# Layer 0's last chunk split like the others, and an earlier start for block 1's gathers

### What is the reference?

```python
e = jnp.stack([tbl_0[ids[:, 0]], ..., tbl_38[ids[:, 38]]], axis=1)     # [B, 39, 16]
x0 = xk = e
for idx, (W, b) in enumerate([(w0, b0), (w1, b1), (w2, b2)]):          # 128 maps each
    z = relu(jnp.einsum('bhd,bkd,hks->bsd', x0, xk, W) + b[None, :, None])
    if idx != 2:
        xk, direct_part = z[:, :64, :], z[:, 64:, :]
    else:
        direct_part = z
    direct.append(direct_part)
z = jnp.sum(jnp.concatenate(direct, axis=1), axis=-1)                  # [B, 256]
h = relu(jnp.concatenate([z, dense_ctx], axis=1) @ W_top1 + b_top1)
h = relu(h @ W_top2 + b_top2)
y = h @ W_top3
```

### What does the change do?

The last unit of layer 0 (one chunk, `(L, 6, 1)`) becomes a split unit `(S, 6, 1)`: ScalarE rounds it, GpSimd subtracts, TensorE makes three passes, and its product has a place of its own behind the pair's in `sprod0`. The ring of two now counts four units a tile, `SPREAD` places layer 0's seven chunks anew, and the counts that are waited for follow. The second block's indices are loaded ahead of the first block's stores of x; GpSimd gathers 31 fields of block 1 ahead of tile 1 (14 before), 4 within tile 2's work and 4 behind it (12 and 13 before). The x loads of tile 1 and the refill of its unit 0 go between the early and the late rows of tile 0.

```diff
@@ -49,7 +49,7 @@
 
 
     S, L = True, False
-    UNITS0 = [(S, 0, 2), (S, 2, 2), (S, 4, 2), (L, 6, 1)]
+    UNITS0 = [(S, 0, 2), (S, 2, 2), (S, 4, 2), (S, 6, 1)]
     UNITS2A = [(S, 0, 2), (L, 14, 2), (S, 2, 2), (L, 16, 2), (S, 4, 2), (L, 18, 2)]
     UNITS2B = [(S, 6, 2), (L, 8, 2), (L, 10, 2), (L, 12, 2)]
     UNITS1 = UNITS2A + [(S, 6, 2), (L, 10, 2), (S, 8, 2), (L, 12, 2)]
@@ -62,7 +62,7 @@
 
 
 
-    SPREAD = (2, 3, 4, 6, 7, 11, 11)
+    SPREAD = (2, 3, 4, 5, 7, 8, 10)
     SPREAD_FIRST = (3, 4, 4, 5, 5, 5, 5)
     ORDER = ((2, UNITS2A), (1, UNITS1), (2, UNITS2B))
     P_RING, S_RING = 4, 2
...
         x3 = sb("x3", [P, 2, COLS])
         xroll = sb("xroll", [P, C0, COLS])
         xbc = sb("xbc", [P, 2, C1, COLS])
-        prod0 = sb("prod0", [P, 1, COLS])
-        sprod0 = sb("sprod0", [P, SPLIT_N, COLS])
+        sprod0 = sb("sprod0", [P, SPLIT_N + 1, COLS])
         p0_hi = sb("p0_hi", [P, 2, SPLIT_N, COLS], fp32r)
         p0_lo = sb("p0_lo", [P, 2, SPLIT_N, COLS], fp32r)
         prod = sb("prod", [P, P_RING, PLAIN_N, COLS])
...
-        W0_LOADS = 3 * U0 + 1
+        W0_LOADS = 2 * U0 + 1
         W_LOADS = 2 * sum(len([*pieces(0, SPLIT_CHUNKS[n]), *pieces(SPLIT_CHUNKS[n], C1)]) for n in (1, 2))
-        N0, S0 = len(UNITS0), sum(split for split, *_ in UNITS0)
+        N0, SINGLE = len(UNITS0), len(UNITS0) - 1
         LAST = BLOCKS * TILES - 1
         RING0 = 2
 
         def buf0(t, k):
 
-            return (S0 * t + k) % RING0
-        assert S0 * TILES % RING0 == 0
+            return (N0 * t + k) % RING0
+        assert N0 * TILES % RING0 == 0
 
         def used0(g, k):
 
-
-            return N0 * g + k - 1 if k >= RING0 else N0 * (g - 1) + S0 + k - 1
-
-
+            return N0 * g + k + 1 - RING0
+
+        def product0(k):
+
+            return sprod0[0:R0, SPLIT_N:SPLIT_N + 1, :] if k == SINGLE else sprod0[0:R0, 0:SPLIT_N, :]
+
+        def product0_sem(k):
+
+            return single0_ready if k == SINGLE else sprod0_ready
+
+        def product0_count(g, k):
+
+            return g + 1 if k == SINGLE else SINGLE * g + k + 1
 
         def done(split, g, *pieces):
             return count(split, 1) + g * count(split, 0, 1, 2) + count(split, *pieces)
...
@@ -361,22 +364,23 @@
                                              [[(HALF + 1) * P, HALF], [ROLL * HALF * P, m], [1, P]])
                             sp.dma_start(out[a * HALF:(a + 1) * HALF, c - start:c - start + m, :],
                                          rolled).then_inc(w_in, 16)
+            load_ids(1)
             save_rows(0)
-            load_ids(1)
             sp.wait_ge(xT_saved, XT_SAVES * 16)
             load_x3(0, 0)
             for k in (0, 3, 1, 2):
                 load_unit0(0, 0, k)
             load_early(0, 0)
+            load_x3(0, 1)
+            refill_units0(0, 0, 0, (0,))
             load_late(0, 0)
-            load_x3(0, 1)
-            refill_units0(0, 0, 0, (0, 3, 1, 2))
+            refill_units0(0, 0, 0, (1, 2, 3))
             sp.wait_ge(w_lo_ready, 3)
             load_early(0, 1)
             load_x3(0, 2)
             refill_units0(1, 0, 1, (0, 1))
             load_late(0, 1)
-            refill_units0(1, 0, 1, (3, 2))
+            refill_units0(1, 0, 1, (2, 3))
 
             def step(i, t, fetch, last):
                 g = i * TILES + t
@@ -395,7 +399,7 @@
                 if t == 0 and turn(i) == 0 and not last:
                     save_rows(i + 1)
                 if not (last and t + 3 >= TILES):
-                    refill_units0(g + 2, i, t + 2, (3, 2))
+                    refill_units0(g + 2, i, t + 2, (2, 3))
                 if not (last and t + 2 >= TILES):
                     sp.wait_ge(plain_ready, done(L, g, 0, 1, 2))
                     load_late(i + (t + 2) // TILES, (t + 2) % TILES)
...
@@ -475,35 +479,35 @@
             def layer0(i, t, before_low=None, between=None):
                 g = i * TILES + t
 
-                def multiply(out, k, ready):
+                def multiply(k):
                     _, c, n = UNITS0[k]
                     pool.wait_ge(unit0_in[k], (g + 1) * 16)
-                    nc.gpsimd.tensor_tensor(out[0:R0, 0:n, :],
-                                            x3[0:R0, t % 2, :].unsqueeze(1).to_broadcast([R0, n, COLS]),
-                                            xroll[0:R0, c:c + n, :], ALU.mult).then_inc(ready, 1)
+                    nc.gpsimd.tensor_tensor(product0(k), x3[0:R0, t % 2, :].unsqueeze(1).to_broadcast([R0, n, COLS]),
+                                            xroll[0:R0, c:c + n, :], ALU.mult).then_inc(product0_sem(k), 1)
 
                 def subtract_high(k):
+                    n = UNITS0[k][2]
                     pool.wait_ge(l0_used, used0(g, k))
-                    pool.wait_ge(hi0_ready, S0 * g + k + 1)
-                    nc.gpsimd.tensor_tensor(p0_lo[0:R0, buf0(t, k), :, :], sprod0[0:R0, :, :],
-                                            p0_hi[0:R0, buf0(t, k), :, :], ALU.subtract).then_inc(lo0_ready, 1)
+                    pool.wait_ge(hi0_ready, N0 * g + k + 1)
+                    nc.gpsimd.tensor_tensor(p0_lo[0:R0, buf0(t, k), 0:n, :], product0(k),
+                                            p0_hi[0:R0, buf0(t, k), 0:n, :], ALU.subtract).then_inc(lo0_ready, 1)
 
                 pool.wait_ge(x3_in[t % 2], (i * (TILES // 2) + t // 2 + 1) * X3_LOADS * 16)
-                pool.wait_ge(lo0_ready, S0 * g)
-                multiply(sprod0, 0, sprod0_ready)
+                pool.wait_ge(lo0_ready, N0 * g)
+                multiply(0)
                 subtract_high(0)
-                pool.wait_ge(lo0_ready, S0 * g + 1)
-                multiply(sprod0, 1, sprod0_ready)
+                pool.wait_ge(lo0_ready, N0 * g + 1)
+                multiply(1)
                 if before_low:
                     before_low()
                 subtract_high(1)
-                pool.wait_ge(l0_used, N0 * g)
-                multiply(prod0, 3, prod0_ready)
-                pool.wait_ge(lo0_ready, S0 * g + 2)
-                multiply(sprod0, 2, sprod0_ready)
+                pool.wait_ge(lo0_ready, N0 * g + 2)
+                multiply(2)
+                multiply(SINGLE)
                 if between:
                     between()
                 subtract_high(2)
+                subtract_high(SINGLE)
 
             def body(i, before, fetch, last):
 
@@ -539,7 +543,7 @@
                     if fetch and t == turn(i):
                         fetch_rows()
 
-            BLOCK1 = (14, 26)
+            BLOCK1 = (31, 35)
             pool.wait_ge(idx_in, 16)
             gather(range(FIELDS))
             pool.wait_ge(transposed, XT_HALVES)
...
+                act.wait_ge(product0_sem(k), product0_count(g, k))
                 if not isinstance(g, int) or used0(g, k) > 0:
                     act.wait_ge(l0_used, used0(g, k))
-                nc.scalar.activation(p0_hi[0:R0, buf0(t, k), :, :], sprod0[0:R0, :, :], ACT.Copy).then_inc(hi0_ready, 1)
+                nc.scalar.activation(p0_hi[0:R0, buf0(t, k), 0:n, :], product0(k), ACT.Copy).then_inc(hi0_ready, 1)
 
             act.nop().then_inc(z2_read, 1)
-            act.wait_ge(w0_ready, 2)
+            act.wait_ge(w0_ready, 1)
             nc.scalar.activation(w_hi[0][0:R0, :, :], staged[0][0:R0, :, :], ACT.Copy).then_inc(w_hi_ready, 1)
             for t in range(XT_HALVES):
                 save_transposed(0, t)
@@ -640,6 +645,8 @@
                     if t == turn(i) and not last:
                         save_transposed(i + 1, 1)
                     round_high(splits[2:])
+                if not (last and t + 2 >= TILES):
+                    round0(g + 2, t + 2, SINGLE)
                 if not (last and t + 3 >= TILES):
                     round0(g + 3, t + 3, 0)
                 splits = splits_of(g, t, 2, last)
@@ -652,7 +659,7 @@
                 act.wait_ge(plain_used, n + P_RING)
                 nc.scalar.activation(d2[:, t % 2, :], z2[:, :], ACT.Relu, bias=bias[:, 2:3]).then_inc(z2_read, 1)
 
-            for k in range(S0):
+            for k in range(N0):
                 round0(0, 0, k)
             feed0(0, 0)
             splits = [u for u in first_units() if u.split]
@@ -662,6 +669,7 @@
             round0(1, 1, 1)
             round_high(splits[3:])
             round0(1, 1, 2)
+            round0(1, 1, SINGLE)
             feed1(0, 0, count(L, 1))
             round0(2, 2, 0)
             for t in range(TILES):
...
@@ -775,28 +781,29 @@
 
             def first_layer0():
 
-                def multiply0(out, k, ready):
+                def multiply0(k):
                     _, c, n = UNITS0[k]
                     dve.wait_ge(unit0_in[k], 16)
-                    nc.vector.tensor_tensor(out[0:R0, 0:n, :],
-                                            x3[0:R0, 0, :].unsqueeze(1).to_broadcast([R0, n, COLS]),
-                                            xroll[0:R0, c:c + n, :], ALU.mult).then_inc(ready, 1)
```

(60 more changed lines are left out.)

### What does the profiler show before the change?

How to read it: one execution, slowest core, us unless ns; L and a number is a source line. 1 busy time by engine, 2 the same in 40 slices (tenths; PEclk the granted TensorE clock), 3 DMA queues, 4 the chain that set the end, 5 groups by cost and what they waited for, 6 DMA issues and landing times.

```text
span 2602.0 us, 27653 instructions
## 1 busy us (share of the span) xinstructions
PE 2462.4 (95%) x7872; PEld 1478.6 (57%) x7872; DVE 2210.3 (85%) x1873; ACT 1099.5 (42%) x1284; POOL 1747.1 (67%) x1262
## 2 busy tenths in 40 slices
PE   0568899999999999999999999999999999999999
PEld 0335466666666666666666666666666665666643
DVE  1467799999999999999999989999999999999950
ACT  0233344444444444444444444444444444444422
POOL 5467678677867778676767867676767877645210
PEclk9889899999999999999999999999999999999999
DMA  7847477778866687877766887777667887667310
GB/s 207 240 132 220 133 234 207 213 191 223 229 206 199 199 239 193 211 207 236 202 212 201 208 228 201 214 203 242 202 189 212 214 218 214 215 206 219 122 49 0
DMA packets 302381, 513.26 MB, mean 197 GB/s; under 512 B 31481, under 2 KB 67182, under 8 KB 302348
## 3 DMA queue, kind: packets, MB, share of 16 engines
q1 hardware_dynamic: 281420, 505.77, 66.4%
q0 software_dynamic: 20928, 7.12, 2.8%
HBM read 489.05 MB, written 32.06 MB: 200 GB/s over the span
## 4 chain that ended last, share of the span: by engine, by line
PE 79%; POOL 10%; issue 4%; DMA 2%; DVE 2%; SPq 1%; ACT 1%; ACTq 0%; POOLq 0%; DVEq 0%
PE z L858 39%; PE z L825 12%; PE z L827 11%; PE z L826 11%; POOL emb L448 6%; POOL sprod L481 2%; PE z L881 2%; POOL p_lo L488 2%; DMA xroll<-x_transposed 1%; DVE p_lo L741 1%; PE z L955 1%; ACT p_hi L606 1%; SPq L313 1%; PE tp L819 1%; PE z L943 0%
## 5 line engine op out<-in xcount | busy, mean ns | idle before, releaser
L858 PE MATMUL z<-prod,w 128*128 128x512 f32 x2816 | 1307.6, 594 | 0.0
L606 ACT ACTIVATE p_hi<-sprod 128x1024 fp32r<-128x1024 f32 x576 | 588.3, 1021 | 865.7 <-DVE sprod L734 857.6
L825 PE MATMUL z<-p_hi,w_hi 128*128 128x512 f32 (+1 forms) x1536 | 854.8, 556 | 79.1 <-DVE p_lo L741 41.4
L734 DVE TENSOR_TENSOR prod<-z,xbc 128x1024 f32<-128x1024 f32 x704 | 849.8, 1215 | 0.0
L741 DVE TENSOR_TENSOR p_lo<-sprod,p_hi 128x1024 fp32r<-128x1024 f32 x576 | 705.6, 1225 | 140.7 <-ACT p_hi L606 136.4
L858 PEld LDWEIGHTS z<-prod,w 128*128 128x128 f32 x2816 | 535.2, 190 | 451.2 <-issue 401.1
L734 DVE TENSOR_TENSOR sprod<-z,xbc 128x1024 f32<-128x1024 f32 x576 | 709.9, 1233 | 90.3 <-ACT z L573 59.7
L488 POOL TENSOR_TENSOR p_lo<-sprod,p_hi 120x1024 fp32r<-120x1024 f32 x189 | 450.0, 2381 | 440.1 <-ACT p_hi L589 439.3
L448 POOL DMA_INDIRECT emb<-tbl,idx x624 | 594.9, 953 | 204.5 <-issue 174.8
L827 PE MATMUL z<-p_hi,w_lo 128*128 128x512 f32 (+1 forms) x1536 | 610.4, 397 | 0.0
L826 PE MATMUL z<-p_lo,w_hi 128*128 128x512 f32 (+1 forms) x1536 | 609.0, 396 | 0.0
(11 more groups left out here) (52 smaller groups left out, 326.9 us busy)
## 6 DMA issues: line engine op xcount, KB each, us to landing
xbc<-x_transposed SPq DMA_DIRECT2D x192, 768.0 KB, 10.8
xroll<-x_transposed SPq DMA_DIRECT2D x192, 512.0 KB, 10.8
xbc<-x_transposed SPq DMA_DIRECT2D x192, 512.0 KB, 10.4
xbc<-x_transposed SPq DMA_DIRECT2D x64, 1024.0 KB, 8.1
x_transposed<-xT SPq DMA_DIRECT2D x64, 312.0 KB
xroll<-x_transposed SPq DMA_DIRECT2D x64, 256.0 KB, 12.9
xbc<-x_transposed SPq DMA_DIRECT2D x64, 256.0 KB, 11.8
x<-x_transposed SPq DMA_DIRECT2D x192, 80.0 KB
```

The costliest lines, as they stand in the source:

```text
L606: nc.scalar.activation(p_hi[:, u.buf, :, :], sprod[:, :, :], ACT.Copy).then_inc(hi_ready, 1)
L734: nc.vector.tensor_tensor(out[:, 0:n, :], xk[:, :].unsqueeze(1).to_broadcast([P, n, COLS]), xbc[:, b, c:c + n, :], ALU.mult).then_inc(read ...
L825: nc.tensor.matmul(out, w_hi, hi, start=start, stop=False)
L858: last = nc.tensor.matmul(z[:, :], w[n][:, ch - SPLIT_CHUNKS[n], :], prod[:, u.buf, j, :], start=start, stop=stop)
```

### What were the times without the change?

| | |
|---|---|
| median of 3 runs | 2600.47 us |
| profiled execution, its own time | 2603.77 us |
| its span | 2602.0 us |
| TensorE matmul busy | 2462.4 us, 95% |
| VectorE busy | 2210.3 us, 85% |
| GpSimd busy | 1747.1 us, 67% |
| ScalarE busy | 1099.5 us, 42% |
| chain that ended last: TensorE, GpSimd | 79%, 10% |
| DMA, mean over the span | 197 GB/s |

### Did it help?

Run time went up by 13.3%.

The changed kernel takes 2947.81 us (median of 5 runs, 2943.17 to 2948.5) against 2600.8 us, a ratio of 1.1328 with a 95% interval of 1.1313 to 1.1344: 347 us slower. The direction was forecast; the size was not, since some 190 us had been forecast and 2947.81 us lies above the range (2700 to 2920). The profiled execution took 2947.87 us, its span is 2946.1 us.

What follows compares the result with a forecast made beforehand. TensorE was taken to bound the kernel, busy 1917.70 of 1920 us. From 2600 us, less 11 (chunk) and 15 (start), plus 213 (chain), came 2787 us, predicted as 2790 us, range 2700 to 2920 us.

Steps and rivals of the forecast that it cites:

- The direction: Whole kernel: 93% chance for slower, 6% for faster, 1% for within 0.2%.
- The chain: In each of 61 steps TensorE waits through ScalarE's unit 0 rounding and VectorE's subtraction: about 3.5 us, 213 us.
- The clock: If the clock also falls in each new gap, 100 us more; not counted in the sum.
- GpSimd fits in: GpSimd's added subtraction should fit into the longer tile; no cost was put in the sum.
- The cheaper chunk: Layer 0's last chunk on TensorE: 0.69 us in place of 0.87 us, gain 0.17 us a tile, 11 us.
- The start: More gathers ahead of tile 1 take away most of the 11.05 us stall and some small ones: 15 us.

### Why the direction of the prediction was right and its size wrong

**The main cause.** With four split units a tile in a ring of two buffers, the high half of layer 0's unit 0 needs the buffer of the tile before's unit 2, which TensorE finishes at the very end of layer 1's piece; ScalarE, in its fixed order, waits for that ahead of the rounding that TensorE needs next. That wait alone, put into the kernel before with no chunk split, takes 2947.08 us against 2602.72 us, as much as the whole change with 2947.81 us (that the two are equal is a coincidence, as said under the clock). Why it costs so much is in two parts: the chain through two roundings on ScalarE and a subtraction on VectorE back to TensorE leaves TensorE idle for 3.32 us and loses 3.58 us (in the changed kernel in 59 tiles, 211 us; in 13 of them the stall is 4.72 us), and behind the stalls the granted clock falls.

**The chain: right, in place and size.** The prediction read one occurrence of it in the trace of the kernel before (3.28 us) and priced it at 3.5 us a tile, 213 us. The trace of the changed kernel has it at 3.58 us from pass to pass. The Trainium skill, "Perfetto Trace Analysis", section "Optimization Strategy", says to find the gaps on the engine that should be saturated and which semaphore ends them, and that a gap that repeats can mean too few buffers. The trace agrees: a gap of 3.32 us, or of 4.72 us in one tile of four, repeats in each steady tile, and it is the release of a buffer in a ring of two that starts the chain.

**The clock: the step that failed.** The prediction's sum left it out, and named it only as 100 us "if the clock also falls", on the strength of a low clock after one stall of 11 us. It fell after stalls of 3.32 us too: steady granted clock 0.96 in the changed kernel, 0.94 in the one with the wait alone, 1.00 before. Even with these 100 us the sum, 2887 us, is below the 2947.81 us measured, since other terms were missing too. At the lower of the two levels (1.2 in place of 2.4 GHz) passes stand 0.43 us apart and not 0.23. In the changed kernel the tile from 925.16 to 966.20 us takes 41.04 us with no slow pass in it, and the one from 1095.05 to 1138.86 us, with the same two stalls, 43.81 us with slow passes. A tile with the wait alone takes 42.67 us where 36.81 and 3.58 make 40.39, so some 2.3 us a tile is the clock's, 130 us of the 344 in all (60 tiles at 3.58 us are 215). In the changed kernel the blocks from 366.45 to 2422.04 us take 171.3 us each, against 147.25 us before: 6.0 us a tile, of which some 1.2 are left for the clock when the stalls are taken off, about 72 us in all. So the clock took some 130 us with the wait alone and some 72 us in the changed kernel, where the wait for z2 and the late products, less the earlier start, stand in for the rest: the two totals meet by chance. The Trainium skill, "TensorE: Matmul & The Clock Gate", section "What's actually happening", has the clock at only two levels, with idleness bringing it down; the traces agree: nearly all passes stand 0.23 or 0.43 us apart, and the slow ones come behind stalls.

**The wait for z2: not seen.** The prediction looked at where the new order put unit 2, and not at what it left empty: behind the last plain unit there had been two layer-0 chunks, which hid ScalarE's read of z2. Now there is none, and TensorE waits 0.86 us and loses 1.13 us in most tiles, some 63 us in all (46.4 us of idle time and 0.27 us more at each of 62). Taken away alone it gave only 3 us (2944.42 us), with the clock low for longer (0.94), so this loss and the clock's do not simply add.

**GpSimd fits in: wrong.** The prediction said that GpSimd's extra subtraction fits into the longer tile. It has the time, but not the order. GpSimd waits for the single chunk's rounding, which ScalarE does last, and only then makes the next tile's unit 0. With unit 2 freed early and the single chunk last, so that neither of the two waits above is left, the kernel still took 2803.97 us, with stalls of 1.2, 2.5 and 4.7 us and a granted clock of 0.97; rounding the single chunk two places earlier brought it to 2604.93 us. So the change had two circles, each enough to stall TensorE. In the changed kernel the second one mostly runs beside the first and shows where unit 0's product is late, once in a block of four tiles: 4.72 us of stall and not 3.32.

**The cheaper chunk: right as a price, worth nothing here.** A saving of 0.17 us a tile, 11 us, was forecast. With the stalls gone the tile takes 36.72 us, because one chunk of 0.70 us no longer covers the read of z2 and 0.43 us is lost there. With the start's part and the split in the best order tried 2604.93 us was measured, with the start's part and no split 2580.23 us: the split costs some 25 us even then, 17 of them in the steady blocks (148.4 against 147.25 us each).

**The start: right in kind.** 15 us was forecast, and alone it gave 21.7 us (2580.23 us). In the changed kernel little of it can be seen: TensorE's work in the first 320 us is 188.39 us, no more than before (189.84 us), since the stalls begin there too: 5.74 and 9.71 us in the first two tiles, where the kernel with the start alone has none and 2.82 us.

**The sum.** With 59 tiles at 3.58 us (211), the longer stalls of the first two tiles (13), the wait for z2 (63), unit 0's product late (13 times 1.4 us, 18), the clock (72), less the chunk (10) and the start (22), it makes 345 us; 347 us were measured. The parts for z2 and the clock are an estimate from one trace, good to some 15 us each, and the clock's is what the other parts leave of the steady blocks: that the sum comes out there says nothing for it by itself.

### What carries over to other kernels?

When a ring gets one more user a turn, write down anew which instruction frees each buffer, and follow the in-order engine that waits for it: what stands behind that wait is delayed too, and if TensorE needs it next, the circle costs its whole latency in each turn. Work between two stages that looks like filler may be hiding a read; before moving it, look for what runs beside it. Price a stall on TensorE that comes in each turn with the slow passes behind it, and not by its idle time alone.

### What did the runs show of the hardware?

- Stalls of 3.32 us, once in tiles of 41 to 44 us, can have the low clock behind them. Behind the start they had slow passes in 17 of 44 tiles of the changed kernel, in 55 of 57 of the kernel with the wait alone, and in all 44 of the changed kernel with the single chunk moved back.
- Shorter ones can too. With unit 2 earlier and the single chunk last, slow passes came behind 13 of the 19 stalls of 2.5 us and behind none of the 25 of 1.2 to 1.4 us; the steady granted clock was 0.97. In the kernel whose repeated stalls were 1.05 to 1.6 us it stayed at 1.00, and no slow pass was found between 480 and 2400 us.
- Taking 40 us of idle time from TensorE, the wait for z2, gave 3 us, with the mean clock going from 0.96 to 0.94. Why the low level held longer there is not settled.
